# Adding half of the score products by accumulating DMAs ahead of TensorE

### What is the reference?

```python
h = _layernorm(x) * (1 + ca) + sa              # x: 8 x 1024 x 128
Q, K, V = proj(Wq, bq), proj(Wk, bk), proj(Wv, bv)   # as n, h=16, s, d=8
scores = jnp.einsum('nqhd,nkhd->nhqk', Q, K) * scale
attn = jax.nn.softmax(scores, axis=-1)
out = jnp.einsum('nhql,nlhd->nqhd', attn, V)
```

### Which lines change?

For the first two chunks of each group (j = 0, 1), GpSimd waits for its product, does a small multiply, and issues a DMA that adds the products of d 4..7 to those of d 0..3 in SBUF (128 partitions, 4 KB each). TensorE waits for that DMA and sums four parts instead of eight. Chunks 2 and 3 of each group are as before. GpSimd also waits once for the identity's load ahead of its first product.

```diff
+        FOLDED = (0, 1)
+        fold_mark = sb("fold_mark", [P, 1])
+        folded = [sem(f"qk_folded{j}") for j in FOLDED]
...
                         ALU.mult).then_inc(qk_prod_ready, 1)
+                    if j in FOLDED:
+                        half = qk_prod[c % QK_RING]
+                        pool.wait_ge(qk_prod_ready, k + 1)
+                        nc.gpsimd.tensor_tensor(fold_mark[:, :], ident[:, 0:1], ident[:, 0:1], ALU.mult)
+                        pool.dma_start(half[:, 0:D // 2, :, :], half[:, D // 2:D, :, :],
+                                       accum_op=ALU.add).then_inc(folded[FOLDED.index(j)], 16)
...
+            pool.wait_ge(ident_in, 16)
             score_products(0, 0, 0)
...
-                    pe.wait_ge(qk_prod_ready, CU * v + j + 1)
-                    for d in range(D):
+                    terms = D
+                    if j in FOLDED:
+                        terms = D // 2
+                        pe.wait_ge(folded[FOLDED.index(j)], 16 * v + 16)
+                    else:
+                        pe.wait_ge(qk_prod_ready, CU * v + j + 1)
+                    for d in range(terms):
                         last = nc.tensor.matmul(score[g][:, j, :], ident[:, :],
-                                                flat(qk_prod[c % QK_RING][:, d, :, :]), start=d == 0, stop=d == D - 1)
+                                                flat(qk_prod[c % QK_RING][:, d, :, :]), start=d == 0, stop=d == terms - 1)
```

### Where does the old version spend its time?

How to read it: one execution, slowest core, us unless ns; L and a number is a source line. 1 busy time by engine, 2 the same in 40 slices (tenths; PEclk the granted TensorE clock), 3 DMA queues, 4 the chain that set the end, 5 groups by cost and what they waited for, 6 DMA issues and landing times.

```text
span 888.9 us, 15664 instructions
## 1 busy us (share of the span) xinstructions
PE 789.5 (89%) x5051; PEld 687.6 (77%) x5051; DVE 634.5 (71%) x1171; ACT 367.7 (41%) x754; POOL 613.4 (69%) x390
## 2 busy tenths in 40 slices
PE   4899999999999999748898797899999999999763
PEld 3688888888888888637595565778999899998661
DVE  5289999999998998958668556224666566667863
ACT  4314141414242311128668243444565565565420
POOL 0979797979797979550274577774677755557881
PEclk9999999999999999869999999999999999999997
DMA  4850101010101031027152111122555545547785
GB/s 165 293 176 0 48 1 48 1 48 1 47 4 44 14 106 24 1 71 244 57 167 71 39 52 46 55 87 66 153 157 158 159 150 159 156 140 219 228 271 182
DMA packets 61163, 91.29 MB, mean 103 GB/s; under 512 B 25904, under 2 KB 36416, under 8 KB 60704
## 3 DMA queue, kind: packets, MB, share of 16 engines
q1 hardware_dynamic: 51584, 70.95, 26.2%
q0 software_dynamic: 8640, 17.84, 5.8%
q10 hardware_dynamic: 864, 1.57, 0.5%
HBM read 64.11 MB, written 35.67 MB: 112 GB/s over the span
## 4 chain that ended last, share of the span: by engine, by line
PE 39%; POOL 6%; ACT 4%; DVE 4%; issue 3%; DMA 1%; ACTq 0%; POOLq 0%; SPq 0%; DVEq 0%
PE ps L972 12%; PE ps L940 6%; PE ps L931 5%; PE ps L961 3%; PE ps L963 3%; PE ps L962 3%; POOL results_scratch L850 3%; ACT feed_space L1052 2%; PE ps L949 1%; PE ps L901 1%; PE ps L920 1%; PE ps L980 1%; PE ps L893 1%; POOL feed_space L859 1%; POOL feed_space L857 1%
## 5 line engine op out<-in xcount | busy, mean ns | idle before, releaser
L221 POOL TENSOR_TENSOR attend_qk_prod<-attend_qkv 128x2048 f32<-128x2048 f32 x64 | 235.5, 3706 | 63.1 <-ACT attend_qkv L295 63.1
L552 PE MATMUL ps<-attend_qk_prod,ident 128*128 128x256 f32 x1024 | 228.7, 381 | 0.0
L552 PEld LDWEIGHTS ps<-attend_qk_prod,ident 128*128 128x128 f32 x1024 | 194.7, 191 | 28.9
L850 POOL DMA_INDIRECT results_scratch<-feed_space,feed_ex x142 | 141.1, 994 | 80.7 <-DVE feed_space L1364 48.7
L836 POOL DMA_INDIRECT slots_scratch<-feed_h_rows,feed_slot x128 | 126.3, 987 | 92.1 <-DVE feed_slot L1269 53.8
L1082 ACT ACTIVATE feed_space<-ps,b 128x256 f32<-128x256 f32 x284 | 111.5, 475 | 123.9 <-PE ps L963 123.8
L421 DVE TENSOR_REDUCE attend_sums<-attend_pv_prod_dve 128x128 f32<-128x2048 f32 x48 | 107.7, 2271 | 0.0
L414 DVE TENSOR_TENSOR attend_pv_prod_dve<-ps,attend_qkv 128x2048 f32<-128x2048 f32 x48 | 107.2, 2259 | 0.0
L961 PE MATMUL ps<-feed_x_split,w_high 128*128 128x256 f32 x284 | 87.2, 307 | 7.5 <-issue 5.9
L972 PE MATMUL ps<-feed_w,feed_space 128*128 128x128 f32 x688 | 85.1, 277 | 5.8 <-issue 5.7
L295 ACT ACTIVATE attend_qkv<-ps 128x384 f32<-128x384 f32 x64 | 31.4, 491 | 133.8 <-PE ps L542 133.8
(11 more groups left out here) (225 smaller groups left out, 1328.3 us busy)
## 6 DMA issues: line engine op xcount, KB each, us to landing
feed_w<-in_w_parts SPq DMA_DIRECT2D x43, 256.0 KB, 3.0
slots_scratch<-in_blank SPq DMA_DIRECT2D x8, 1153.8 KB, 18.5
feed_ex<-slots_scratch SPq DMA_DIRECT2D x71, 130.0 KB
mod_rows<-in_w_parts SPq DMA_DIRECT2D x28, 256.0 KB
attend_x<-in_x SPq DMA_DIRECT2D x8, 512.0 KB, 5.1
o_scratch<-attend_out SPq DMA_DIRECT2D x8, 512.0 KB, 4.1
merged<-in_x SPq DMA_DIRECT2D x8, 512.0 KB, 3.7
merged<-o_scratch SPq DMA_DIRECT2D x8, 512.0 KB, 5.7
```

Of the source, the lines that this page charges most:

```text
L221: nc.gpsimd.tensor_tensor(qk_prod[c % QK_RING][:, :, :, :], q.unsqueeze(3).to_broadcast([P, D, H, H]), kk.unsqueeze(2).to_broadcast([P, D, ...
L552: last = nc.tensor.matmul(score[g][:, j, :], ident[:, :], flat(qk_prod[c % QK_RING][:, d, :, :]), start=d == 0, stop=d == D - 1)
L850: nc.gpsimd.indirect_dma_start(scr["results"], bass.IndirectOffsetOnAxis(ap=to(ex[m % RX])[:, q, :], axis=0), y[b][:, q, :], None).then_in ...
```

### How fast was the old version?

| | |
|---|---|
| median of three runs | 888.66 us |
| the profiled execution, its own time | 890.76 us |
| its span | 888.9 us |
| TensorE matmuls busy | 789.5 us, 89% |
| VectorE busy | 634.5 us, 71% |
| GpSimd busy | 613.4 us, 69% |
| L552 TensorE sums of score products, 1,024 records | 228.7 us |
| L221 GpSimd score products, 64 of them, 3,706 ns each | 235.5 us |
| L221, idle of GpSimd ahead of it, ended by ScalarE's L295 | 63.1 us |

### Did it help?

The kernel now needs 3.2% more time.

The changed kernel takes 919.35 us, the kernel before beside it 888.81 us: a ratio of 1.0318, with a 95% interval of 1.0294 to 1.0342. It is 3.2% slower, where 885.0 was forecast. The profiled execution spans 915.1 us (before: 888.9).

What follows compares the result with a forecast made beforehand. TensorE was fullest, with GpSimd and VectorE close; GpSimd's wait for copies behind the second group's sums set the batch. 0.4 us less, seven times, and 1 us at the end gave 885.0 us, range 870 to 904.

Steps and rivals of the forecast that it cites:

- 0.4 us less, seven times, and 1 us at the end: Attention stage: a batch falls from 43.5 to 43.1 us, seven times, plus 1 us at the end; 885.0 us in all.
- The steady batch: Attention stage: GpSimd goes on at 31 to 33 us, 11.3 us remain; 42.5 to 44.3 us a batch, likeliest 43.1.
- TensorE's saving of 1.79 us a chunk: TensorE's sums: 3.57 us a chunk, 1.79 saved per folded chunk, 7.1 us a batch, about 57 us in all.
- 1.8 us of sums: Second group's second fold: after it lands, TensorE sums for 1.8 us, before 1.9 us of projections.
- GpSimd's cost per fold: GpSimd's list: issue, wait for its product and mark add 1.2 to 1.3 us per fold, making 42.4 to 42.8 us.
- The landing: Folding DMA: an estimated 5 to 7 us, including about 1.5 us for moving 0.5 MB and the fixed part.
- The chain of the forecast: Second group's second fold lands at 15 to 17 us; after TensorE's work and the copy GpSimd goes on at 31 to 33.
- The rival that was stated: Folds land after 9 us or more, in-order TensorE holds projections; batch 46 us, total 905; chance of slower overall 0.40.

### Why was the prediction wrong?

**The step that failed.** The forecast took a steady batch of the attention stage ("0.4 us less, seven times, and 1 us at the end") and had no term for the start. The main cause of the slowdown is there. The first two folds (the DMAs that add half of a chunk's products, 0.5 MB each) are issued at 24.6 and 29.6 us, while eight copies of 1.15 MB, which blank slots in DRAM for a later stage, fill the DMA engines (busy share 1.03 to 1.04). They landed after 18.0 and 24.6 us where the median fold takes 4.5, and TensorE stood in order behind them for 15.9 and 8.3 us, with VectorE idle for 36.2. The second batch began 20.8 us late, of 26.2 us lost in the span. With the four folds of the first batch alone left out the time fell from 919.35 to 903.1 us; with all folds kept and only those copies spread over the batches it was 900.3, and the same spreading without folds gave 890.6. The trace before showed those engines full in that stretch (busy share 1.01 from 30 to 50 us); only no compute engine waited for them.

**The steady batch.** Forecast 43.1 us (before: 43.5), measured 44.5 on average, just above the 42.5 to 44.3 that was spanned for it. That is the second step that failed, a term mis-sized: 1.4 us a batch over the forecast, some 8 us over the six batches between the first and the last. Point by point:

- TensorE's saving of 1.79 us a chunk was right where the clock stood at 1.00: a folded chunk took 1.89 us, a whole one 3.6. It was wrong for the second group, where the granted clock was 0.50 and a folded chunk took 3.5 us. The saving in one place turned into a wait of 3.84 us in the next, and the wait halved the clock. The first of the two chunks was not the limit: with eight matmuls put into that wait the first folded chunk was back at 1.89 us, and the batches took 45.2 us on average against 45.4 without them (both with the first batch not folded). The second chunk stayed slow, 3.0 to 3.8 us behind the wait for its fold, where 1.8 us of sums were forecast. In the one batch of the changed kernel where it ran at full clock (1.99 us), the batch took 43.0 us; that this is the cause there no run isolates.
- GpSimd's cost per fold, put at 1.2 to 1.3 us, was 1.1: 0.82 us from the end of a product to the start of the next (214.98 to 215.80), and 0.30 more in that next product (3.97 us for 3.67). With it GpSimd's own list came to 41.9 us where nothing held it (in stretches of the run that had the store and the load of x moved), a little under the 42.4 to 42.8 forecast. In the changed kernel most batches are these 41.9 and two waits for copies, of 2.57 and 0.3 us. Before the change the waits were longer, 4.8 and 1.1, and the list 4.3 us shorter: the folds cost GpSimd more than its waits gave back.
- The landing, put at 5 to 7 us, was 4.5 alone, and 7.3 for the fold that matters, as a store and a load of 0.5 MB each start within 1.1 us of its issue. The chain of the forecast, from this fold through TensorE's in-order list to the copy that GpSimd waits for, was the right one: GpSimd went on 33.4 us after the group's first product (forecast: 31 to 33) and still waited 2.57 us there. With the store and the load moved behind the fold's sums, the step from the issue to the next projections shrank from 10.7 to 7.1 us in every other batch, and GpSimd then ran 41.9 us without a wait.

**The rival that was stated** (landings of 9 us, a batch of 46, 905 us) had the right kind of wait, but it too was priced in the steady state, where the folds landed in 4.5 to 7.3 us. It did not name the start.

**What stays open.** How the steady loss divides between the two transfers beside the fold and the lower clock behind the wait for it is not shown. That both matter is supported by the stretches where the transfers were moved and GpSimd waited for nothing. The totals of those two kernels (with and without the matmuls that fill TensorE's wait) were 909.5 and 912.6 us: in every other batch one small VectorE instruction took 12.6 to 13.3 us beside GpSimd's back-to-back products, and from first product to first product their batches took 44.2 and about 51 us in turn. No run had the late transfers without that block.

### What carries over to other kernels?

Work that is moved to the DMA engines can put them on the critical path, and then everything else that they carry counts, in this kernel above all at the start, where copies are issued as if nobody waited: read the DMA share of every stretch in which the new transfers run, and cost the first round apart from the steady one. Before an engine is relieved, ask what it will wait for next; here TensorE's gain of 7.1 us a batch became waits behind ScalarE and the DMA. A kernel that lives on small gaps between engines can lose them when one is filled up.

### What did the runs show of the hardware?

- An accumulating DMA within SBUF, 128 partitions of 4 KB, landed 4.5 us after its issue at best and in the median, and GpSimd's issue of it took 0.88 us. Beside other traffic the same DMA took 7.3, 9.0, 18.0 or 24.6 us. The first one of a kernel was not slow of itself: it landed in 4.7 us in the run where it was issued at 60.0 us, behind the copies.
- The granted clock of TensorE was 0.50 (1.2 GHz) in the stretch after a wait of 3.84 us with 0.57 us of work in 4.4, and 1.00 again once its list ran without gaps (1.89 us a folded chunk, not 3.5).
- A VectorE instruction of 128 x 8 elements with two SBUF inputs took 12.67 us beside four back-to-back GpSimd products and ended within 0.1 us of their first gap; in the steady batches of the kernel before it took 0.17 to 0.30. Back-to-back products do not always hold it so long: in the first batch of the kernel before it took 3.42 us, from 28.13 us on, amid eight products without a gap (20.61 to 49.65 us). What decides between the two no run here shows. "SBUF — State Buffer" of the Trainium skill, section "Who interferes with whom", states that a VectorE instruction with two SBUF inputs contends with a GpSimd instruction that reads SBUF. The trace agrees, and shows that the wait can outlast several GpSimd instructions (four here).
